# Dispatch of a soft mixture of experts: GpSimd's subtraction one unit behind its multiplication, the products four units behind the logits

### Which function is being tuned?

```python
logits = (jnp.einsum('tzd,ed->tze', x, phi_w) + phi_b).reshape(t, z, n, p)   # n = 64, p = 32
D = jax.nn.softmax(logits, axis=3)
C = jax.nn.softmax(logits, axis=2)
X_tilde = jnp.einsum('tznp,tzd->npd', D, x)
...
Y = jnp.einsum('tznp,npH->tzH', C, Y_tilde)
```

### Which lines change?

The subtraction of unit n-1 is issued after the multiplication of unit n, where it had been issued right after the multiplication and the rounding of its own unit. The products come 4 units after the logits instead of 3, and there are 4 buffers of parts instead of 3. The four cut pieces of a unit stay at the end of the loop body, so that those of the last unit now stand ahead of the last subtraction.

```diff
-    LAG, EX, DISP = 3, 4, 3
+    LAG, EX, DISP = 4, 4, 4
...
+            def low(n):
+                pool.wait_ge(high, n + 1)
+                pool.tensor_tensor(disp[:, n % DISP, 1, :], ex[:, n % EX, :], disp[:, n % DISP, 0, :],
+                                   ALU.subtract).then_inc(d_ready, 1)
+
             for n in range(UNITS_D):
                 pool.wait_ge(r_scaled, n + 1)
                 d = ex[:, n % EX, :].rearrange("p (n q) -> p n q", q=PS)
                 pool.tensor_tensor(d, d, rds[:, n % 2, :].unsqueeze(2).broadcast_to([P, UN, PS]), ALU.mult).then_inc(d_made, 1)
-                pool.wait_ge(high, n + 1)
-                pool.tensor_tensor(disp[:, n % DISP, 1, :], ex[:, n % EX, :], disp[:, n % DISP, 0, :],
-                                   ALU.subtract).then_inc(d_ready, 1)
+                if n:
+                    low(n - 1)
                 for j, piece in PIECE_AFTER[n]:
                     cut_piece(j, piece)
+            low(UNITS_D - 1)
```

### What does the profiler show before the change?

One profiled execution on the slowest core, in us unless ns is written; L12 is line 12 of the kernel. 1 busy time (PEld: TensorE's weight loads), 2 busy tenths in 40 slices (PEclk: granted clock), 3 DMA queues, 4 the chain that ended last, 5 costly groups with the idle time before them and its releaser, 6 DMA issues. The chain is left out here.

```text
span 4621.1 us, 95006 instructions
## 1 busy us (share of the span) xinstructions
PE 4212.9 (91%) x39150; PEld 1875.0 (41%) x39150; DVE 4020.9 (87%) x5551; ACT 3224.8 (70%) x6007; POOL 863.2 (19%) x966
## 2 busy tenths in 40 slices
PE   7699999999999799969997999999999997998799
PEld 4222222322222466638762222223222225655487
DVE  5799999999987788859958999999999867987699
ACT  3377898888999455535544789988889994555354
POOL 2100001100001476710001000011000013766000
PEclk9799999999999899989997999999999998999899
DMA  7100000000000122273141000000000001222632
GB/s 176 68 16 8 2 15 16 9 15 9 2 2 2 36 94 90 92 260 125 59 119 35 22 2 2 15 16 9 15 9 2 2 2 53 96 87 91 242 143 77
DMA packets 96665, 246.75 MB, mean 53 GB/s; under 512 B 14820, under 2 KB 59188, under 8 KB 87860
## 3 DMA queue, kind: packets, MB, share of 16 engines
q1 hardware_dynamic: 91464, 234.10, 13.8%
q0 software_dynamic: 4768, 6.59, 1.2%
HBM read 140.81 MB, written 98.58 MB: 52 GB/s over the span
## 5 line engine op out<-in xcount | busy, mean ns | idle before, releaser
L851 ACT ACTIVATE a_att_pt<-ps 128x512 f32<-128x512 f32 (+3 forms) x2304 | 1145.3, 561 | 207.8 <-PE ps L783 179.0
L851 ACT ACTIVATE b_att_pt<-ps 128x512 f32<-128x512 f32 (+3 forms) x2304 | 1144.8, 561 | 207.1 <-PE ps L783 178.9
L906 DVE TENSOR_REDUCE a_att_mx<-ps 128x2 f32<-128x1024 f32 (+3 forms) x1040 | 1145.5, 1163 | 84.0 <-PE ps L747 71.1
L906 DVE TENSOR_REDUCE b_att_mx<-ps 128x2 f32<-128x1024 f32 (+3 forms) x1040 | 1145.7, 1164 | 82.1 <-PE ps L747 70.3
L802 PE MATMUL ps<-a_att_pt,a_v 128*17 128x256 f32 (+1 forms) x8704 | 671.3, 380 | 10.6 <-ACT a_att_osb L838 9.7
L802 PE MATMUL ps<-b_att_pt,b_v 128*17 128x256 f32 (+1 forms) x8704 | 670.4, 380 | 10.6 <-ACT b_att_osb L838 9.7
L783 PE MATMUL ps<-a_q,a_k 51*128 51x512 f16 (+3 forms) x1152 | 362.4, 369 | 0.2 <-ACT a_att_pt L851 0.2
L783 PE MATMUL ps<-b_q,b_k 51*128 51x512 f16 (+3 forms) x1152 | 360.9, 368 | 0.2 <-ACT b_att_pt L851 0.2
L747 PE MATMUL ps<-a_k,a_q 48*128 48x512 f16 (+3 forms) x1152 | 294.2, 379 | 49.9 <-DVE a_att_mx L906 41.1
L747 PE MATMUL ps<-b_k,b_q 48*128 48x512 f16 (+3 forms) x1152 | 294.3, 379 | 47.2 <-DVE b_att_mx L906 38.9
L783 PE MATMUL ps<-b_att_q,b_att_k 51*128 51x512 f16 (+3 forms) x1152 | 331.8, 365 | 1.3 <-ACT b_att_pt L851 0.8
(11 more groups left out here) (330 smaller groups left out, 6736.5 us busy)
## 6 DMA issues: line engine op xcount, KB each, us to landing
logits_kept<-f_disp_kept SPq DMA_DIRECT2D x64, 512.0 KB, 2.6
f_mix_lg<-logits_kept SPq DMA_DIRECT2D x16, 2048.0 KB, 7.9
logits_kept<-g_disp_kept SPq DMA_DIRECT2D x64, 512.0 KB, 2.6
g_mix_lg<-logits_kept SPq DMA_DIRECT2D x16, 2048.0 KB, 11.6
f_mix_ct<-in_expert_w SPq DMA_DIRECT2D x64, 256.0 KB, 6.4
g_mix_ct<-in_expert_w SPq DMA_DIRECT2D x64, 256.0 KB
a_parts_q<-a_qkv_cut SPq DMA_DIRECT2D x24, 256.0 KB
a_parts_k<-a_qkv_cut SPq DMA_DIRECT2D x24, 256.0 KB
```

The costliest lines, as they stand in the source:

```text
L851: act.activation(pt[:, s % PT_RING, i, 0:width], ps[:, at:at + width], ACT.Exp, scale=unscale).then_inc(pt_ready, 1)
L906: dve.tensor_reduce(mx[u % 2][:, h:h + 2, t, c], both, AX.X, ALU.max).then_inc(ring_read, 1)
```

### How fast was the old version?

| what | before |
|---|---|
| device time, median of 3 runs | 4622.35 us |
| profiled execution: time, span | 4622.8 us, 4621.1 us |
| GpSimd multiplications of the first dispatch, first start to last start (64 units) | 1609.3 to 1971.7 us |
| the same of the second dispatch | 3896.4 to 4258.8 us |
| idle time of GpSimd ahead of multiplications, first dispatch | 42.4 us in 20 waits |
| one multiplication (median) / one subtraction (mean) of GpSimd | 1.913 us / 2.133 us |
| granted TensorE clock, 1640 to 1760 us | 1.00 |
| busy in 1640 to 1680 us (40 us): PE, DVE, ACT, POOL | 38.63, 36.52, 22.24, 29.05 us |

### What was expected?

A ring of engines, not one, was taken to bound dispatch at 5.5 us a unit, a second ring at 5.24. Per layer 8, 7 and perhaps 1 us gained, 3 lost: net 13, 26 for both, so 4596 us, range 4581 to 4612.

### What happened to the run time?

New time over old: 0.9948, so faster.

The kernel after takes 4594.13 us (median of 9 runs, 4590.05 to 4609.32) against 4621.08 us before (9 runs, 4611.67 to 4623.11): ratio 0.9948, 95% interval 0.9937 to 0.9959.

The account below looks back on a forecast made before the run.

Parts of the forecast that it names:

- The wait for the rounding leaves GpSimd's loop: GpSimd's 1.21 us wait for ScalarE's rounding, between multiplication and subtraction, goes; 1.91 + 2.13 leaves about 1.2 us free a unit.
- one unit more of lead ends TensorE's wait: TensorE's 0.65 us wait for the subtraction every third unit, returning as 0.78 us before a multiplication, should end.
- the unit falls to 5.24 us, not to GpSimd's 4.1: Both dispatches: a unit goes from 5.5 us to 5.24 us, where GpSimd's own work would allow 4.1.
- 8 forecast for the first half: First half of a dispatch: 0.78 us saved in every third of some 30 units, 8 us a layer.
- A second ring: Rounding to next scaling 2.94 us, scaling to multiplication 0.30, multiplication to rounding 2.00: 5.24 us a unit, TensorE close to that.
- The start may give 1 us: Start of a dispatch: a possible gain of 1 us.
- The wait of 2.12 us after a turn stays: Second half: of 4.4 us by which eight units exceed 41.9 us, the 2.12 us wait after turning remains.
- the cut pieces (2.3 us in eight units) fit into GpSimd's free time: Second half: some 2.3 us of cut pieces in eight units now go into GpSimd's free time.
- the 7 forecast: Second half: three times the 2.3 us of cut pieces saved, 7 us.
- The end loses 3 us a layer: Last subtraction stands behind unit 62's and four cut pieces, 4.5 us together, less the 1.21 us wait: 3 us lost.
- 13 us a layer, 26 us in all, 4596 us: Net gain over start, both halves and end: 13 us a layer, 26 us for both, giving 4596 us.

### Why was the prediction right, and where its terms were off?

The main cause is the lag. Before, one path set the pace: from a multiplication through rounding and subtraction to the products 5.30 us (1777.10 to 1782.40), from there to the next logits 2.63 us (to 1785.03), to their maxima 2.79 us (to 1787.82), and to the multiplication three units on 5.78 us (to 1793.60), since VectorE takes these maxima before it makes that unit's sums. The last three of these rows, in the timeline of before:

```profile
1785.03 2.75 PE L1139 MATMUL ps<-f_phi,f_xlnT 128*128 128x512 f16 x12
...
1787.82 1.23 DVE L1251 TENSOR_REDUCE f_disp_md<-ps 128x32 f32<-128x1024 f32 x1 [1.03 <-PE ps L1139]
...
1793.60 1.91 POOL L1229 TENSOR_TENSOR area<-area,f_disp_rds 128x1024 f32<-128x1024 f32 x1 [0.77 <-ACT f_disp_rds L1187]
```

Together that is 16.50 us, and with products three units behind the logits it carried three units, 5.50 us each: 27 units took 148.6 us. With products four units behind, the same path carries four, 4.1 us each, and no longer binds. With the lag of four alone, and GpSimd's old order, the two dispatches took 18.9 us less than before; the whole change gave 30.3 us. So about 60% of the gain in the dispatches comes from the lag.

The new order on GpSimd gives the other 11.4 us, and only on top of the lag. It wins in the second half alone, 11.4 and 8.3 us from unit 36 to 63 in the two dispatches; 3.1 us are lost at each end, and the remaining 2 us at the start and at the change of halves. The order has a price, as it puts a subtraction behind the next unit's multiplication, so that the path carries one unit less. With the order alone that multiplication came 4.05 us ahead of the products (1700.33 to 1704.38); with 2.63, 2.79 and 5.78 us again, the path is an estimated 15.25 us, for two units at a lag of three and for three units at a lag of four. The first is 7.6 us a unit, and the order alone at a lag of three made the kernel 345 us slower, at 8.65 us a unit; the second is 5.08 us, just under the 5.21 us that a unit takes anyway. The order uses most of the slack that the lag made.

Step by step:

- *The wait for the rounding leaves GpSimd's loop, one unit more of lead ends TensorE's wait, and the unit falls to 5.24 us, not to GpSimd's 4.1.* It came to 5.21 us, and units 6 to 33 gave 7.9 us in the first dispatch, with 8 forecast for the first half. The lead did that: with GpSimd's old order this stretch gave 7.8 us. That the new order makes the path carry one unit less the prediction did not count; the longer lead covered it.
- *A second ring, from rounding to scaling to multiplication to rounding, holds the unit, and TensorE is close to it.* Half right: both stand at the same place, and TensorE is the slower by 0.01 us. With a third of TensorE's products left out, units took 5.20 us and TensorE was idle 0.69 us in each, so the ring allows no less. With all products TensorE needs 5.21 us: with the whole change but only three buffers of parts, its logits came 5.21 us apart without a wait, while GpSimd's multiplications, catching up, came 5.20 us apart. After the whole change TensorE's matmuls were busy 40.00 of 40 us between 1640 and 1680 us. The Trainium skill, "Perfetto Trace Analysis", section "Identifying the Most-Contended Engine", says that matmul busy time is not a good measure of how close TensorE is to its peak, because matmuls are pipelined. Here it did not mislead, but it did not show the second limit.
- *The start may give 1 us.* Under-sized: up to unit 6 the first dispatch gained 3.7 us and the second 4.6 us. The lag alone gained 5.1 and 4.6 there. With a lag of three, TensorE waited 3.67 us for the first products before it made the fifth unit's logits, 24.7 us after the first; with a lag of four these came 17.8 us after the first.
- *The wait of 2.12 us after a turn stays, and the cut pieces (2.3 us in eight units) fit into GpSimd's free time.* The pieces did leave the path, but part of what they cost came back: after a turn the scaling is 2.19 us late (3.39 less the usual 1.20), and VectorE's joining of the column maxima, 1.45 us long, makes the next unit 0.94 us late. Eight units fell by 1.53 us, not by 2.3. The stretch from unit 36 to 63 still gave 6.7 us, near the 7 forecast, but by luck: units 36 to 45, up to the first turn, alone gave 3.3 us, which the sum of three times 2.3 did not have.
- *The end loses 3 us a layer, since the last subtraction stands behind another one and four cut pieces.* Measured: 3.1 us in each dispatch.
- *13 us a layer, 26 us in all, 4596 us.* The medians differ by 26.95 us. The profiled dispatches gave 14.1 and 16.2 us. The start gave 8.3 us where 2 were forecast, other stretches and the rest of the profiled program, 1.6 us longer, took part of it back; so the total is closer than its terms.

Why the order helps in the second half at all is seen with the lag alone: there the pieces stayed in a loop without free time, TensorE waited 2.04 us for the last piece and 2.83 us for a slot, the following logits took 4.26 instead of 2.75 us, and the stretch from unit 36 to 63 was 4.7 and 1.6 us longer than before in the two dispatches. With the new order that stretch is 6.7 us shorter than before in both.

The fourth buffer of parts does nothing measurable under the new order: with three, the second dispatch took 370.6 us, as with four, and the first 371.4 instead of 373.1.

### What carries over to other kernels?

In a pipeline of in-order engines, write down the path that comes back to its own start and divide its length by the units that it spans; here 16.50 us over three units was the pace, and no engine's busy time showed it. Moving an operation behind the next unit's takes its wait off one engine, and leaves that path one unit less to span: it needs the lag first, and without it this kernel lost 345 us. To see whether a full engine is the only limit, lighten it: here the unit went from 5.21 to 5.20 us, so a second limit stood right behind the first.

### What did the runs show of the hardware?

TensorE's clock made some short waits dearer than their length. With the order alone, products after a wait of 4.65 us took 4.46 us, where 24 matmuls elsewhere take 2.79; with the lag alone, logits after waits of 2.04 and 2.83 us, with only eight transposes between, took 4.26 us instead of 2.75. The granted clock of these stretches was 0.80 to 0.91 (order alone, seven stretches of 40 us between 1640 and 1920 us) and 0.91 (lag alone, 1840 to 1920 us). After the whole change the longest wait at the first turn was 1.88 us, and the logits behind it took 2.77 us, at a granted clock of 1.00. The length of the wait alone does not decide it: with a third of the products left out, logits after a wait of 2.79 us took 2.76 us at one turn and 4.15 us at the next. The Trainium skill, "TensorE: Matmul & The Clock Gate", section "What's actually happening", says that an idle array is passed only half of the 2.4 GHz clock's pulses. The longer durations of these rows agree with a fall to that lower level, 1.2 GHz, for a part of them.
